# A new order of steps and PSUM banks for a hand-scheduled cross-attention kernel, with 112-row maxima, packed value weights and another layout of the early buffers

### What does this kernel compute?

```python
# x: (64, 256, 320), context: (64, 120, 512), 20 heads of 16
q = heads(x @ to_q_w)
out = 0
for part, wk, wv in ((ctx[:, 0:77], to_k_w, to_v_w), (ctx[:, 77:81], to_k_object_w, to_v_object_w),
                     (ctx[:, 81:85], to_k_others_w, to_v_others_w), (ctx[:, 85:120], to_k_ip_w, to_v_ip_w)):
    p = softmax(q @ heads(part @ wk).T / 4)        # a softmax over each group alone
    out = out + merge(p @ heads(part @ wv))
result = out @ to_out_w + to_out_b + x
```

### What was edited?

All tables of slots and banks are replaced by others. `END` goes from 1947 to 1908. On TensorE the small values' tile stands in another place among the maxima, on SP the inputs, weights, keys and queries are requested in another order, and on ScalarE the image keys' weights are requested later. The same TensorE matmuls are there as before, 1559 instructions as the listing counts them.

- Maxima: `m_part` gets a fourth part that stays zero (one more `memset`), so that the turned maxima have 4 x 4 x 7 = 112 rows and not 84. `q_stack` gets 4 more rows, which the DMA fills with zeros and the scores leave out. The copy into `q_stack` is 168 KB and not 126 KB.
- Packed value weights: the value weights of the three small groups (image, objects, others) land as 1280 elements in a row of a partition, and not as 4 pieces of 320 with gaps.
- Layout: the text context lies below the image context, so it is what the later exponentials overwrite first. The wait of the exponential of pair 10 is for the five tiles of values made of text, and a new wait at pair 19 is for eight tiles; before, pair 10 waited for all nine. The buffers of the inverse denominators move, and `copy_den` of block 0 no longer waits until all values are stored.

```diff
+SHIFTED = SHIFT + NSEG
+VALUES_BEFORE = {FIRST_PAIRS: len(tiles_of(0, TXT)), 19: NVT - 1}
-LD_X = ((14,), (41,), (103,), (233,), (428,), (571,), (649,), (776,))
+LD_X = ((7,), (57,), (119,), (276,), (367,), (586,), (655,), (812,))
...
-        q_stack = sb("q_stack", [NROW + SHIFT, R, SLOTS, S], BF16)
+        q_stack = sb("q_stack", [NROW + SHIFTED, R, SLOTS, S], BF16)
-        m_part = sb("m_part", [P, 2, PARTS, NSEG * SLOTS], BF16)
-        m_t = sb("m_t", [SHIFT * PLACES, NC, S], BF16)
+        m_part = sb("m_part", [P, 2, PARTS + 1, NSEG * SLOTS], BF16)
+        m_t = sb("m_t", [SHIFTED * PLACES, NC, S], BF16)
...
+            txt_hi = esb("txt_hi", [P, KC, TXT], F32R)
+            txt_land, txt_lo = split_in_place(early, "txt", [P, KC, TXT])
             ip_hi = esb("ip_hi", [P, KC, IPS], F32R)
             ip_land, ip_lo = split_in_place(early, "ip", [P, KC, IPS])
-            txt_hi = esb("txt_hi", [P, KC, TXT], F32R)
-            txt_land, txt_lo = split_in_place(early, "txt", [P, KC, TXT])
...
+        def packed(tensor):
+            return tensor[:, :, :].rearrange("p k c -> p (k c)")[:, 0:KC * C].rearrange("p (k c) -> p k c", k=KC)
...
             def load_wv_others(*_):
                 sp.wait_ge(small_proj, 1)
-                load(sp, oth_land[:, :, 0:C], "wv2", load_in["voth"])
+                load(sp, packed(oth_land), "wv2", load_in["voth"])
...
-                        rows = m_part[:, half, :, :].rearrange("p a s -> p (a s)")[:, third:PARTS * NSEG * SLOTS:NC]
+                        rows = m_part[:, half, :, :].rearrange("p a s -> p (a s)")[:, third:(PARTS + 1) * NSEG * SLOTS:NC]
...
-                if n == FIRST_PAIRS:
-                    act.wait_ge(v_proj, NVT)
+                if n in VALUES_BEFORE:
+                    act.wait_ge(v_proj, VALUES_BEFORE[n])
...
                 if b == 0:
-                    act.wait_ge(v_proj, NVT)
-                    values_stored(act)
+                    act.wait_ge(v_proj, NVT - 1)
```

More of the change, by code:

```diff
@@ L94 @@
[L94 to L126, removed]
@@ L133 @@
[L133 removed]
+VALUES_BEFORE = {FIRST_PAIRS: len(tiles_of(0, TXT)), 19: NVT - 1}
+LD_TXT = ((18, 23, 42, 28),)
+LD_WK = ((7, 68, 12, 72),)
+LD_WK_IP = ((177,),)
+LD_WQ = ((16,),)
+LD_OBJ = ((182,),)
+LD_IP = ((52,),)
+LD_SMALL = ((79,),)
+LD_ORDER = ((38,),)
+LD_OTH = ((130,),)
+LD_LATE = ((135,),)
+LD_IDENT = ((47,),)
+LD_DEN = ((156,),)
+LD_BCAST = ((642,),)
@@ new lines @@
+LD_HALVES = ((339,),)
+LD_SHIFT = ((616, 384),)
+LD_WV = ((33,),)
+LD_WV_IP = ((361,),)
+LD_WV_OBJ = ((529,),)
+LD_WV_OTH = ((604,),)
+LD_WO = ((328,),)
+LD_BIAS = ((647,),)
+LD_X = ((7,), (57,), (119,), (276,), (367,), (586,), (655,), (812,))
+V_STORE = ((332, 378, 523, 574, 580, 627, 672, 679, 692),)
+HI_WK = ((64, 132, 136, 146),)
+HI_TXT = ((102, 119, 162, 187),)
+LO_WK = ((69, 137, 171, 175),)
+LO_TXT = ((119, 124, 167, 192),)
+FIRST_AT = ((125, 187, 200, 222),)
+HI_WQ = ((123,),)
+LO_WQ = ((142,),)
@@ new lines @@
+HI_IP = ((190,),)
+LO_IP = ((249,),)
+HI_WIP = ((250,),)
+LO_WIP = ((264,),)
+HI_LATE = ((323,),)
+LO_LATE = ((336,),)
+HI_WV = ((166,),)
+LO_WV = ((196,),)
+HI_WVIP = ((428,),)
+LO_WVIP = ((461,),)
+HI_WO = ((406,),)
+LO_WO = ((433,),)
+MIX_WO = ((475,),)
+K_HIGH = ((237, 240, 343, 346, 358, 361, 384, 415, 418, 446),)
+K_REST = ((241, 245, 349, 353, 373, 395, 399, 419, 444, 457),)
+K_MID = ((246, 291, 354, 364, 386, 400, 403, 425, 482, 604),)
+K_LOW = ((282, 296, 361, 369, 391, 405, 409, 448, 591, 633),)
@@ L421, in mt_bank @@
         def mt_bank(b):
-            return bank("turn", b, 0)[0:SHIFT * PLACES, 0:NC * S // 2].bitcast(BF16).rearrange("p (a q) -> p a q", a=NC)
+            return bank("turn", b, 0)[0:SHIFTED * PLACES, 0:NC * S // 2].bitcast(BF16).rearrange("p (a q) -> p a q", a=NC)
         def two_banks(b, a):
@@ L733, in values @@
                                 last = nc.tensor.matmul(out[at:at + SMALL, 0:C // 2], small_tok[:, k, row:row + SMALL],
-                                                        land[:, k, half * C // 2:(half + 1) * C // 2], start=(k == 0), stop=(k == KC - 1),
+                                                        packed(land)[:, k, half * C // 2:(half + 1) * C // 2], start=(k == 0), stop=(k == KC - 1),
                                                         tile_position=(0, at), skip_group_check=True)
@@ L740, in values @@
                     product(out[0:n, 0:C], [lambda k, x=x: x[:, k, at:at + n] for x in (ip_hi, ip_lo)],
-                            [lambda k, w=w: w[:, k, 0:C] for w in (wip_hi, wip_lo)], range(KC), v_proj)
+                            [lambda k, w=w: packed(w)[:, k, :] for w in (wip_hi, wip_lo)], range(KC), v_proj)
                     return
@@ L811, in scores @@
                 for h in range(2):
-                    last = nc.tensor.matmul(pair("scores", b, u)[:, h, :], key_slot(b, 2 * u + h), q_stack[:, i, 2 * u + h, :], start=True, stop=True)
+                    last = nc.tensor.matmul(pair("scores", b, u)[:, h, :], key_slot(b, 2 * u + h), q_stack[0:NROW + SHIFT, i, 2 * u + h, :], start=True, stop=True)
                 last.then_inc(b_done, 1)
```

169 lines of the change are left out of this document (82 added, 87 removed), and 54 rows, old and new, of tables (EXPS, MAX_BANK, NORMALISE, NORMS).

### Where does the old version spend its time?

The page is one execution under the profiler, slowest core; times in us unless marked ns, Lnnn a source line. Parts: engine busy times, 40 slices in busy tenths (PEclk is TensorE's granted clock), DMA queues, the critical chain, the costliest instruction groups (busy, mean ns, idle before and its releaser), DMA issues.

```text
span 208.8 us, 5135 instructions; the slowest of 8 cores (204.8 to 208.8 us)
## 1 busy us (share of the span) xinstructions
PE 182.7 (88%) x1906; PEld 149.8 (72%) x1906; DVE 149.3 (72%) x273; ACT 123.4 (59%) x301; POOL 106.5 (51%) x156
## 2 busy tenths in 40 slices
PE   0058999999998599899889999998999999999993
PEld 0048899799986479667856888775986975968563
DVE  0218356917598953457968999987999999479961
ACT  2255767687433617797887379694375774941430
POOL 0042575656484550437387759844145462348481
PEclk9999999999999959999999999999999999999999
DMA  5899976496753993985774650874761144022223
GB/s 113 235 333 326 304 239 177 93 293 180 232 164 73 286 250 88 211 243 151 211 184 141 156 152 25 183 229 98 199 192 65 36 125 155 13 91 67 106 61 126
DMA packets 26625, 34.48 MB, mean 165 GB/s; under 512 B 3416, under 2 KB 22608, under 8 KB 26576
## 3 DMA queue, kind: packets, MB, share of 16 engines
q1 hardware_dynamic: 25592, 31.57, 54.6%
q10 hardware_dynamic: 1008, 2.58, 3.9%
HBM read 15.55 MB, written 3.85 MB: 93 GB/s over the span
## 4 chain that ended last, share of the span: by engine, by line
PE 63%; ACT 7%; DMA 7%; DVE 7%; SPq 6%; issue 4%; POOL 3%; POOLq 0%; ACTq 0%
PE banks L823 9%; PE banks L849 7%; DMA x_sb<-in_x_last 7%; PE banks L812 7%; PE banks L836 7%; PE banks L667 6%; PE banks L787 6%; PE banks L758 4%; DVE p_sb L1087 4%; PE banks L762 3%; ACT p_sb L963 3%; PE banks L862 3%; SPq L580 3%; PE banks L865 3%; PE banks L760 2%
## 5 line engine op out<-in xcount | busy, mean ns | idle before, releaser
L1073 DVE TENSOR_REDUCE m_sb<-banks 128x8 f32<-128x616 f32 x80 | 45.9, 615 | 14.9 <-PE banks L787 14.9
L1087 DVE TENSOR_TENSOR p_sb<-banks,p_sb 120x512 f32<-120x512 f32 x80 | 49.6, 680 | 1.6 <-PE banks L836 1.5
L963 ACT ACTIVATE p_sb<-banks 120x512 f32<-120x512 f32 x80 | 44.0, 610 | 6.6 <-PE banks L812 5.7
L1159 POOL TENSOR_TENSOR att_lo<-t_raw,att_hi 128x256 fp32r<-128x256 f32 x24 | 17.4, 731 | 23.7 <-ACT t_raw L993 23.5
L787 PE MATMUL banks<-k_stack,q_stack 96*128 96x120 bf16 x320 | 23.1, 220 | 5.2 <-ACT q_rest L929 1.7
L1107 POOL TENSOR_TENSOR x_lo<-x_sb,x_hi 128x512 fp32r<-128x512 f32 x8 | 10.3, 1282 | 33.8 <-ACT x_hi L907 33.8
L787 PEld LDWEIGHTS banks<-k_stack,q_stack 96*128 96x128 bf16 x320 | 18.7, 100 | 10.6 <-issue 5.9
L812 PE MATMUL banks<-q_stack,k_stack 108*120 108x256 bf16 x160 | 25.6, 277 | 0.3
L758 PE MATMUL banks<-x_hi,wq_hi 128*112 128x256 f32 x72 | 21.3, 320 | 3.9 <-POOL x_hi L1110 3.9
L836 PE MATMUL banks<-inv_stack,bcast_sb 96*120 96x256 bf16 x160 | 24.6, 275 | 0.1
L1115 POOL TENSOR_TENSOR q_rest<-q_rest,q_part 112x256 f32<-112x256 f32 x24 | 16.4, 691 | 11.9 <-ACT q_rest L929 11.7
(11 more groups left out here) (100 smaller groups left out, 404.6 us busy)
## 6 DMA issues: line engine op xcount, KB each, us to landing
q_stack<-q_part SPq DMA_DIRECT2D x48, 168.0 KB, 3.4
xres<-in_x SPq DMA_DIRECT2D x8, 320.0 KB, 3.1
out<-xres SPq DMA_DIRECT2D x8, 320.0 KB, 3.2
x_sb<-in_x_t SPq DMA_DIRECT2D x8, 256.0 KB, 6.1
k_stack<-k_blk SPq DMA_DIRECT2D x24, 78.8 KB, 3.1
k_stack<-k_blk SPq DMA_DIRECT2D x12, 157.5 KB, 3.4
inv_stack<-inv_part SPq DMA_DIRECT2D x24, 64.0 KB, 2.4
q_stack<-m_t SPq DMA_DIRECT2D x8, 126.0 KB
```

The lines of the kernel that those rows point to most:

```text
L963: nc.scalar.activation(p_pair(n), pair("scores", b, u), ACT.Exp, scale=SCALE).then_inc(exp_done, 1)
L1073: nc.vector.tensor_reduce(dst(first, first + 1), src[:, :, :, at:at + n], AX.X, ALU.max)
L1087: nc.vector.tensor_tensor(p_pair(n), pair("spread", b, u), p_pair(n), ALU.mult).then_inc(p_done, 1)
```

### What were the times without the change?

| | us |
|---|---|
| three runs, median (lowest, highest) | 214.27 (212.79, 215.62) |
| span of the profiled execution, slowest core (core 0) | 208.8 |
| spans of the eight cores | 204.8 to 208.8 |
| PE busy, share | 182.7 (88%) |
| VectorE busy, share | 149.3 (72%) |
| ScalarE busy, share | 123.4 (59%) |
| GpSimd busy, share | 106.5 (51%) |

### What was predicted before the run?

PE was taken as the limit from block 0's to block 7's denominators, with slack and a clock loss before, rooted in SP's queue. Clock 3.4, waits 1.0 and moved work 0.6 made 5.0 us: median 209.3, range 205.3 to 214.5.

### Did it help?

The edit saved 3.0% of the run time.

The changed kernel takes **205.77 us** (median of 4 runs, 205.51 to 207.12), the kernel before beside it 213.53 (4 runs, 212.22 to 215.62): a ratio of 0.970, with a 95% interval of 0.961 to 0.979. Forecast were 209.3 us and a range of 205.3 to 214.5. So the time lies inside the range, but at its low end. Either is more than the 5.0 of the sum.

The account below looks back on a forecast made before the run.

Parts of the forecast that it names:

- The root: SP's DMA queue from the key copies to block 5's input causes PE's waits; that request comes about 3.9 us sooner.
- rival (d): Small values' tile waits for the others' value weights and holds the maxima behind it: slower, 216.6 us; chance 0.09.
- (a): Clock falls all the same on at least one core, between 60 and 90 us: only 1.6 us gained, 212.7; chance 0.20.
- PE waiting at L746 for over 2 us: Sign, in the profile after, that the slower case with the small values' tile had come true.
- The clock: Core 0's clock loss at 70 to 80 us comes back: 3.4 us taken, bounds 0 and 3.45.
- The waits: PE's 1.66 us wait behind block 5's input goes: 1.0 us taken, bounds 0 and 1.66.
- the start: Up to the first maxima, changed load order: 0 us taken, with 1.5 us either way.
- Work out of the full stretch: Block 3's to block 7's denominators: fewer output and spread matmuls, 0.6 us taken of 1.9 counted.
- The 112 rows at 0: Maxima's copy with a third more bytes: issued in 0.60 us for 0.84, gain taken as 0.
- The packed weights at 0: Small groups' value weights landing in pieces of 5120 bytes for 1280: can only help their landing, gain taken as 0.
- Rival (b): Shorter queue and moved output work count in full (0.7 and 1.3 more), the start gives 1.5: 205.8 us; chance 0.13.

Follow-up runs that it names:

- e6: Kernel before with block 5's input requested 6 DMAs earlier on SP: 211.70 us, ratio 0.998 to the kernel before.
- e5: Changed kernel with the others' value weights requested about 8 DMAs earlier on SP, beside the objects': 208.03 us, ratio 0.987 to the kernel before.
- e8: Changed kernel with the small groups' value weights landing unpacked, in 4 pieces of 1280 bytes per partition: 209.14 us, ratio 0.986 to the kernel before.
- e10: Changed kernel with the small values' tile moved on TensorE behind block 0's scores: 209.18 us, ratio 0.983 to the kernel before.
- e3: Changed kernel with the old order up to block 3's denominators, the new order behind: 215.61 us, ratio 1.017 to the kernel before.
- e4: Changed kernel with the new order up to block 3's denominators, the old order behind: 211.09 us, ratio 0.997 to the kernel before.
- e7: Kernel before with eight output matmuls of block 4 and its finish moved behind block 7's denominators: 213.88 us, ratio 1.009 to the kernel before.
- e2: Kernel before (84-row maxima, unpacked weights, old layout and waits) with all new tables of slots and banks: 207.41 us, ratio 0.979 to the kernel before.
- e11: Changed kernel with 84 rows of maxima as before, without the zero part: 206.52 us, ratio 0.970 to the kernel before.
- e1: Changed code (112-row maxima, packed weights, new layout and waits) with all old tables of slots and banks: 212.73 us, ratio 1.0035 to the kernel before.
- e12: Changed kernel with the others' value weights requested just ahead of block 5's input and one key copy: 204.36 us, ratio 0.965 to the kernel before.

### Why was the prediction right or wrong?

**The root: wrong.** The step that failed is "SP's queue is the root", with block 5's input at the end of it. The queue did get shorter by five DMAs, and the input was requested at 60.3 to 62.8 us (forecast 61 to 62.5), on core 0 2.4 us sooner. But e6 moves the same request 3 to 4 us in the kernel before and gains nothing. SP's queue stands in the chain of core 6 too, but what stands at its end are the value weights, requested right behind the input, and their landing of 9.66 us. What the runs show in place of the root is that the time between 60 and 76 us depends on when several transfers land that are under way together: the objects' and the others' value weights (9.7 us on core 6 before, 8.7 after), the input, and the query and key copies. e5, e8 and e10 each change this at one point, and each loses between 2.3 and 3.5 us, e8 at the tile and the other two at the maxima that wait for key copies. In the new order the weights have landed 3.2 us earlier (73.6 to 70.4), and no core waits for a key copy for more than 1.15 us between 60 and 80 us. That this is the gain up to D0 is argued from landings and waits; no run gives the kernel before these landings alone.

**One core was read.** Core 0 is the slowest of its execution, but the tile's wait for the weights, rival (d), was already there before on seven cores. On core 0 it was 0.44 us long and without a named releaser, as the maxima came late too; yet its own rows have the landing, 8.3 us from a request at 66.5 us, right behind the one at 65.88. The prediction priced this wait as what the change might bring. It also named signs of being wrong: a clock that falls between 60 and 90 us (a), and PE waiting at L746 for over 2 us (d). Core 6 shows both and core 5 the second, and the kernel is still faster.

**The clock: right in size on core 0, too large a part of the sum.** Forecast 3.4 us for core 0. Its PE busy time went from 182.7 to the sum of the five stretches above, 179.4: 3.3 us, with the same matmuls. The granted clock is 1.00 in all its stretches. But core 1 holds 1.000 before and after, its PE busy time falls by 1.1 us all the same (179.5 to 178.4), and its span by 5.4, from 204.8 to 199.4. So most of what the cores gain does not need the clock, which was two thirds of the sum. That it comes back because the gaps ahead of the fall are shorter, from four maxima groups, now parted, and from the weights' sooner landing, is argued; how much each gives was not separated. The length of one gap does not decide it: after, a wait of 2.22 us on core 6 goes with a fall, and one of 2.13 us at the same tile on core 5 with none.

**The waits: half a hit.** M0 to D0 was to lose 4.4 us on core 0 (3.4 + 1.0, D0 near 82.5); it lost 2.6, and the start another 1.4 of the 1.5 allowed either way, so D0 came at 82.7. The two misses cancel in the landmark.

**Work out of the full stretch: mis-sized.** The term was 0.6 of a counted 1.9 us. Measured: -2.8 us on core 0, -3.2 in the median. The reason given for taking little, that the tail keeps its length, was wrong too, as the tail grew by 0.6 (core 0) to 1.2 us. The interval that e3 and e4 single out tells what was missed. The kernel after has between the denominators of blocks 4 and 5 eight output matmuls less (they stand on three lines, of which one is shown), and also 16 maxima and 16 attention matmuls less, as this view by line shows, before first (core 0, 144.4 to 159.2 us), then after (138.7 to 150.3):

```profile
L865 PE MATMUL banks<-wo_hi,att_lo 128*128 128x320 f32 x9 | 2.7, 309 | 0.0
L787 PE MATMUL banks<-k_stack,q_stack 96*128 96x120 bf16 x34 | 2.6, 216 | 0.0
L849 PE MATMUL banks<-p_sb,v_sb 120*32 120x256 f32 x32 | 2.1, 385 | 0.0
```
```profile
L878 PE MATMUL banks<-wo_hi,att_lo 128*128 128x320 f32 x6 | 1.8, 309 | 0.0
L800 PE MATMUL banks<-k_stack,q_stack 96*128 96x120 bf16 x18 | 1.4, 216 | 0.0
L862 PE MATMUL banks<-p_sb,v_sb 120*32 120x256 f32 x16 | 1.1, 385 | 0.0
```

By the time from one start to the next (0.147 us for an output matmul, 0.055 for a maxima matmul, 0.067 for an attention matmul) that is 1.2 + 0.9 + 1.1 = 3.2 us, as much as the interval lost. The maxima and attention matmuls went into the three other intervals of the stretch (16 and 16 more there, and 6 spread matmuls less), and those did not get longer in sum. One of them is the interval of e7, where 1.2 us of output matmuls only filled a wait for the exponentials. So the counted total, equal but for 1.9 us, was not the measure. The likely account is that the old order had matmuls of no hurry in the one interval where nothing was waited for, while others had room that the busy share hid; e7 shows such room in one of them, and for the rest it is argued from these lengths. Of the 2.8 us on core 0, 1.9 are counted work and 0.4 idle time (0.56 to 0.19); the last 0.5 is not shown as idle in either trace, and stays open.

**Before D3.** No term stood for D0 to D3. It lost 1.8 us on core 0, 1.0 of it idle time; e2 has the same in the median of the cores, so it is the order. What in the order gives it stays open.

**The parts.** The 112 rows at 0: right by e11 for the span, which the sum was about; outside the span they save some 0.35 us, which nobody expected. The issue of the copy fell from 0.84 to 0.60 us:

```profile
L597 SPq DMA_DIRECT2D q_stack<-m_t x8: 570/601/633, 65.7 to 164.5; - x8
```

Eight times 0.24 us on SP's queue bought nothing in the span. By the rule of the Trainium skill ("DMA: Bandwidth & Descriptors", "Why a DMA increments its semaphore by 16 and not by 1") both copies have 7 rows for each engine. No trace here shows the landing of the 84-row copy, so whether it lands as soon as the other is not tested; the 112-row copy lands in 3.9 us, the queries' copy of the same size in 3.4. The packed weights at 0: wrong, once the new order stands. In the old order e1 shows nothing for them, in the new one e8 gives 3.3 to 3.4 us, where the tile waits for the others' weights on all cores; e2, which has the new order and the old pieces too, is only 1.6 to 2.0 us slower than after, so the size is uncertain by that much.

**From the span to the median.** The sum gave a span of 203.8 and the profiled execution after has 203.7. That is luck: the sum was made of core 0's terms, and 203.7 is core 6. Core 0 went from 208.8 to 200.8. Of these 8.0 us the start gave 1.4, M0 to D0 2.6, D0 to D3 1.8 and D3 to D7 2.8, and the end cost 0.6; the sum had 0, 4.4, 0, 0.6 and 0. And the saving was carried to a median that lay 5.5 us above the span of before. Of these 5.5 us, 2.1 to 2.3 are time outside the span, as in every run of before beside the experiments; the rest, some 3.3, says that the profiled execution of before was a short one against those three runs. After, the median lies only 2.1 us above the profiled span, 1.8 and 0.3. That is 3.4 of the 3.5 us by which the median was missed. Three readings fit: the execution of before was a lucky one; the three runs of before were unlucky, as its medians beside the experiments are 211.9 to 212.7 us; and the order after has less to lose on an unlucky core (the three runs before span 2.8 us, those after 1.6). Rival (b), with its 205.8 and a chance of 0.13, had the size, and in part the terms: on core 0 the start gave 1.4 of its 1.5, and the moved work more than its 1.9, but the waits did not give its 0.7.

### What carries over to other kernels?

Where all cores run the same order, read the wait ahead of each suspected instruction on all of them: the slowest core's longest wait may be a local one, and the cure for it exposes the next wait behind the same transfers. Compare also a core that lacks the suspected cause: core 1 never lost its clock, and gained 5.4 us. A stretch in which an engine is fully busy need not be bound by it; ask of each interval between two marks what its last instruction waited for, and move work without hurry from the intervals that wait for nothing to those that wait. A change of data layout that is worth nothing under one order can be worth 3 us under another, so try the parts with both.

### What did the runs show of the hardware?

- The same 640 KB of weights from DRAM, asked for while input, queries and keys are copied, landed in 4.2 to 11.7 us (core 5 and core 0 of e3), in after in 4.3 to 8.7, depending on core and order; a key copy behind them took 6.51 us (e5, core 7) and 9.27 us (e12, core 1).
- PE busy for 48.94 of 49.10 us held a granted clock of 1.00 (core 6 after, D3 to D7, and the same on the others); a wait of 2.22 us up to 71.39 us went with a granted clock of 0.66 from 70 to 75 us on that core, while one of 2.13 us up to 73.13 us on core 5 left it at 1.00:

```profile
70.00:75.00 5.00, 3.61 (x49) 2.90 (x50) 1.45 (x5) 1.39 (x5) 4.39 (x7) 0.66 0.62 173
```

- The price of the lower clock on the same 32 matmuls: 2.36 us for the small values' tile on core 6, 1.29 at full clock on core 0.
- With 84 rows in place of 112 in the maxima's copy, and nothing else altered but the zero part, the time outside the span was 2.1 to 2.2 us in place of 1.8 in every run (e11 and after).
